# Attention inside a four-layer graph kernel: reciprocals and value products share one PSUM bank, scores rotate over three

### What does this kernel compute?

```python
def _L2_gnn_ref(h, W, adj):                    # h: 32 x 256 x 128, W: 128 x 384
    qkv = h @ W
    qkv = qkv.reshape(Bn, Nn, 3, H, HEAD_DIM).transpose(2, 0, 3, 1, 4)
    q, k, v = (qkv[0], qkv[1], qkv[2])
    mask = jnp.where(adj == 0, -jnp.inf, 0.0)
    scores = jnp.einsum('bhid,bhjd->bhij', q, k) / np.sqrt(HEAD_DIM) + mask
    attn = jax.nn.softmax(scores, axis=-1)
    out = jnp.einsum('bhij,bhjd->bhid', attn, v)
    return out.transpose(0, 2, 1, 3).reshape(Bn, Nn, OUT_DIM)

x = _layernorm(x + _L2_gnn_ref(x, L2_gnn_W, adj), axis=-1)
```

### What was edited?

The turned reciprocals of a batch and its value products now share bank 2, a half each, for both batches of a pair. So PE may turn the reciprocals of a batch only after DVE has multiplied those of the batch before (`av_c`, where it was `rc_c`), and ACT copies the turned reciprocals out only after the value products have been written too (`av`, where it was `rc_t`). Bank 7 goes to the scores: units 0 to 7 of a pair use banks 3, 4, 3, 4, 7, 3, 4, 7. The scores of a unit wait for the maximum of the unit that last used its bank: 3 units back for most, 2 back for units 2 and 3, 5 back for unit 4.

```diff
+        S_BANK = {2: 3, 3: 4, 4: 7, 5: 3, 6: 4, 7: 7, 0: 3, 1: 4}
+        S_BACK = {j: next(n for n in range(1, 9) if S_BANK[(j - n) % 8] == S_BANK[j]) for j in range(8)}
+        rc_bank, av_bank = bank[2][:, 0:N], bank[2][:, N:2 * N]
...
                         for h in range(2):
-                            ins = dve.tensor_tensor_reduce(pr(j0)[:, h * N:(h + 1) * N], bank[3 + j0 % 2][:, h * N:(h + 1) * N],
+                            ins = dve.tensor_tensor_reduce(pr(j0)[:, h * N:(h + 1) * N], bank[S_BANK[j0]][:, h * N:(h + 1) * N],
...
                         dve.wait_ge(s["av"], 2 * t3 + (b + 1))
                         dve.wait_ge(s["rc_c"], 2 * t3 + (b + 1))
-                        dve.tensor_tensor(o, bank[2][:, b * N:(b + 1) * N], o, ALU.mult).then_inc(s["av_c"], 1)
+                        dve.tensor_tensor(o, av_bank, o, ALU.mult).then_inc(s["av_c"], 1)
...
-                        act.wait_ge(s["rc_t"], 2 * t3 + (b + 1))
-                        act.activation(att_out[:, cols(t3, W)][:, b * N:(b + 1) * N], bank[7][:, b * N:(b + 1) * N],
+                        act.wait_ge(s["av"], 2 * t3 + (b + 1))
+                        act.activation(att_out[:, cols(t3, W)][:, b * N:(b + 1) * N], rc_bank,
                                        ACT.Copy).then_inc(s["rc_c"], 1)
...
-                        if j0 >= 2 or past(t0, 1):
-                            pe.wait_ge(s["mx"], 8 * t0 + (j0 - 1))
-                        o = bank[3 + j0 % 2]
+                        if j0 >= S_BACK[j0] or past(t0, 1):
+                            pe.wait_ge(s["mx"], 8 * t0 + (j0 - S_BACK[j0] + 1))
+                        o = bank[S_BANK[j0]]
...
                         pe.wait_ge(s["rc_b"], 2 * t3 + (b + 1))
                         if b or past(t3, 1):
-                            pe.wait_ge(s["rc_c"], 2 * t3 + b)
+                            pe.wait_ge(s["av_c"], 2 * t3 + b)
                         for r in range(2):
-                            ins = pe.transpose(bank[7][:, b * N + r * P:b * N + (r + 1) * P], rc_r(b, r), ident[:, :])
+                            ins = pe.transpose(rc_bank[:, r * P:(r + 1) * P], rc_r(b, r), ident[:, :])
                         ins.then_inc(s["rc_t"], 1)
...
-                        if b or past(t3, 1):
-                            pe.wait_ge(s["av_c"], 2 * t3 + b)
                         for m in range(NB):
                             for head in range(HEADS):
...
-                                ins = mm(bank[2][head * DH:(head + 1) * DH, b * N:(b + 1) * N]
+                                ins = mm(av_bank[head * DH:(head + 1) * DH, :]
```

### What did one profiled run look like?

One profiled execution on the slowest core, in us unless ns is written; L12 is line 12 of the kernel. 1 busy time (PEld: TensorE's weight loads), 2 busy tenths in 40 slices (PEclk: granted clock), 3 DMA queues, 4 the chain that ended last, 5 costly groups with the idle time before them and its releaser, 6 DMA issues.

```text
span 874.3 us, 16915 instructions
## 1 busy us (share of the span) xinstructions
PE 808.0 (92%) x4890; PEld 626.3 (72%) x4890; DVE 676.9 (77%) x1648; ACT 643.7 (74%) x1473; POOL 210.6 (24%) x266
## 2 busy tenths in 40 slices
PE   7998998988999999999998778999999998999995
PEld 6984337888778889998785226666666674598895
DVE  4878795766698988877668966888888886666784
ACT  3656595555798877867554577999999997858697
POOL 5620001110000202000005715445544530106400
PEclk8999998999999999999999798999999999999998
DMA  5350001000000000000000007466555630000023
GB/s 145 97 223 0 1 0 49 1 0 1 25 0 1 25 1 1 1 1 1 1 0 1 0 17 174 110 136 133 129 116 127 144 73 0 1 1 2 15 84 97
DMA packets 37797, 42.26 MB, mean 48 GB/s; under 512 B 5360, under 2 KB 23920, under 8 KB 37232
## 3 DMA queue, kind: packets, MB, share of 16 engines
q1 hardware_dynamic: 36320, 41.17, 18.7%
q10 hardware_dynamic: 1296, 0.42, 0.3%
q0 software_dynamic: 128, 0.00, 0.0%
HBM read 12.21 MB, written 4.19 MB: 19 GB/s over the span
## 4 chain that ended last, share of the span: by engine, by line
PE 53%; DVE 17%; ACT 17%; issue 9%; SPq 1%; ACTq 1%; DMA 1%; DVEq 0%
PE bank L1179 51%; ACT ring L1076 7%; DVE ring L728 2%; ACT hl_hi L1013 2%; PE bank L1428 1%; DVE ring L797 1%; ACT y_hi L1033 1%; ACT spl L1109 1%; DVE ring L763 1%; DVE hl_lo L773 1%; ACT att_out L1092 1%; ACT ring L994 1%; DVE hl_hi L771 1%; DVE pts L815 1%; SPq L402 1%
## 5 line engine op out<-in xcount | busy, mean ns | idle before, releaser
L1056 ACT ACTIVATE ring<-bank,bl 128x512 f32<-128x512 f32 (+1 forms) x252 | 153.4, 652 | 53.5 <-PE bank L1179 52.5
L1076 ACT ACTIVATE ring<-ring,den 128x256 f32<-128x256 f32 x256 | 127.5, 502 | 15.2 <-DVE den L797 15.1
L797 DVE CUSTOM_DVE_ANT_0 ring<-bank,mbias 128x256 f32<-128x256 f32 x256 | 96.3, 419 | 27.6 <-PE bank L1179 27.5
L1179 PE MATMUL bank<-hl_hi,w_hi 128*128 128x512 f32 (+1 forms) x252 | 93.4, 370 | 0.5 <-DVE hl_lo L773 0.5
L1179 PE MATMUL bank<-hl_lo,w_hi 128*128 128x512 f32 (+1 forms) x252 | 93.3, 370 | 0.0
L1179 PE MATMUL bank<-hl_hi,w_lo 128*128 128x512 f32 (+1 forms) x252 | 93.2, 370 | 0.0
L516 POOL CAST stk<-spl 32x1024 fp32r<-32x1024 f32 x64 | 66.1, 1033 | 78.5 <-DVE spl L833 69.0
L1428 PE MATMUL bank<-ident,ring 128*128 128x128 f32 x512 | 79.2, 278 | 4.6 <-DVE pts L815 1.7
L1179 PE MATMUL bank<-stk 128*128 128x256 f32 x256 | 72.5, 366 | 7.8 <-DVE den L797 6.0
L1179 PEld LDWEIGHTS bank<-stk 128*128 128x128 f32 x256 | 41.2, 193 | 36.8 <-DVE den L797 20.6
L1428 PEld LDWEIGHTS bank<-ident,ring 128*128 128x128 f32 x512 | 58.4, 142 | 11.5 <-DVE pts L815 7.3
(11 more groups left out here) (235 smaller groups left out, 2243.8 us busy)
## 6 DMA issues: line engine op xcount, KB each, us to landing
stk<-spl SPq DMA_DIRECT2D x192, 128.0 KB, 2.4
ring<-in_x_tok SPq DMA_DIRECT2D x32, 128.0 KB, 2.3
X<-in_x_feat SPq DMA_DIRECT2D x4, 1024.0 KB, 8.7
out_x<-ring SPq DMA_DIRECT2D x32, 128.0 KB, 1.8
ring<-in_wih_t SPq DMA_DIRECT2D x4, 256.0 KB, 2.6
ring<-in_whh_t SPq DMA_DIRECT2D x4, 256.0 KB, 2.9
adjs<-in_adj SPq DMA_DIRECT2D x1, 256.0 KB, 2.9
adjt<-in_adj_t SPq DMA_DIRECT2D x1, 256.0 KB, 3.1
```

What stands on the lines that cost most here:

```text
L797: ins = dve.tensor_tensor_reduce(pr(j0)[:, h * N:(h + 1) * N], bank[3 + j0 % 2][:, h * N:(h + 1) * N], mbias[:, r, h, :], -1.0, -NEG, ALU. ...
L1056: act.activation(ring[:, 2 * gate + u, 0:width], bank[2 * gate + u][:, 0:width], ACT.Tanh if gate == 2 else ACT.Sigmoid, bias=bl[:, p - 1, ...
L1076: ins = act.activation(pr(j0)[:, h * N:(h + 1) * N], pr(j0)[:, h * N:(h + 1) * N], ACT.Exp, scale=-1.0, bias=den[:, j0, h:h + 1], accum_ou ...
L1179: return pe.matmul(o, l, r, start=first, stop=last)
```

### How fast was the old version?

| what | before |
|---|---|
| time, median of 3 runs | 875.22 us (873.67 to 878.62) |
| profiled execution: its own time / its span | 876.13 us / 874.3 us |
| mean granted TensorE clock | 0.978 of full speed |
| busy over the whole span | PE 92%, weight loads 72%, DVE 77%, ACT 74%, POOL 24% |
| attention and the layernorm passes beside it | about 520 to 740 us of the span |
| attention's steady state | one pair of batches every 12.45 us (the value products of one pair's second batch start at 620.65 us, the next pair's at 633.10 us) |

### What was expected?

ACT's waits for DVE's maxima, 0.90 us per pair over 16 pairs, bounded any gain at 14 us. The gain counted was 0.33 us x 16 = 5.2 us; 875.2 - 5.2 = 870.0 us, range 863 to 876 us.

### Did it help?

Change in run time: +0.23%.

| what | before | after |
|---|---|---|
| time, median of 20 runs each | 876.38 us (873.67 to 878.62) | 878.22 us (875.64 to 881.10) |
| ratio to before | | 1.0023, 95% interval 1.0014 to 1.0033 |
| profiled execution: its own time / its span | 876.13 / 874.3 us | 878.90 / 877.1 us |
| mean granted TensorE clock | 0.978 | 0.981 |
| PE busy, 580 to 710 us | 123.50 us | 117.98 us |

The changed kernel is slower by 0.23%, some 2 us; 870.0 us had been forecast. The interval of the ratio lies clear of 1. The mean of ten pairs is the time between two starts of a second batch's value products, over ten: 570.86 to 695.35 us before, 571.16 to 695.71 us after.

A forecast was written before the change was run, and what follows sets the result against it.

The forecast's parts named there:

- the change adds and removes no work and moves waits: Whole kernel: the work stays the same; PE's score loads lose nearly all of their 1.5 us wait for maxima per pair.
- those copies as what still limits PE: PE's transposes: 6.1 us of waits for DVE's copies remain, so PE can't lead DVE by more than about two steps.
- that 0.41 us once a pair: Scores behind the value products, at 628.49 us: they start 0.41 us late, counted as gain once per pair.
- 0.33 us of it a pair: Gain counted per pair from the 0.41 us, less a little for steps that hit the copies: 5.2 us over 16 pairs.
- The path that the forecast laid through this place: Loop from scores 0.41 us late through DVE's 0.52 us idle, its copy and PE's next work to ACT's 0.64 us wait.
- ACT's waits for maxima, 0.90 us a pair: Steady attention: ACT, the fullest engine, waits 0.90 us per pair for DVE's maxima, bounding any gain at 14 us.
- the shared bank costs nothing: Bank 2: value products lie about 2 us before ACT's copy, and PE's turning of reciprocals came just behind DVE's multiply.
- The slower case that the forecast named: PE, released early, waits 0.3 us for DVE's multiply at both batches of a pair: 880 us; chance of slower 0.08.

### Why was the forecast wrong?

The main cause of the outcome is this: the third bank for the scores gains nothing, because in the steady part PE's next instruction behind the scores needs a copy by DVE that comes no earlier; and the bank that was shared to free it costs time once, after the last pair: 0.83 us in the rows of the profile, and between 1 and 2 us by the times. With the sharing alone, scores on two banks, the kernel took 877.42 us, ratio 1.0019 (1.0006 to 1.0032), against 1.0023 (1.0014 to 1.0033) for the whole change; with the last of 32 batches taken off the shared bank it took 876.42 us, ratio 1.0004 (0.9995 to 1.0013).

**That the change adds and removes no work and moves waits: right.** The scores' weight loads waited 15.8 us for maxima in 130 us before and 6.5 us after, and the weight loads of the transposes waited 6.1 us for DVE's copies before and 15.7 us after. The forecast had even named those copies as what still limits PE, and then did not apply it to the sum.

**The step that failed: that 0.41 us once a pair, ahead of the scores behind the value products, was lateness that a third bank would take away.** That row is an idle time of the weight loader. The value products had started at 627.50 us and ran 1.07 us, to 628.57 us, and the matmuls of those scores, at 628.50 us, had no idle time before them: PE was busy throughout. The scores of that step depend on a maximum three units back in the changed kernel, where it was two, and the row stood there unchanged, 0.41 us at 628.83 us with the same releaser beside it. So the label named the last semaphore that had come, not what the loader was held by. The forecast took 0.33 us of it a pair, which over 16 pairs is 5.3 us (it says 5.2); measured, the pair got 0.006 us longer. With half of the value products left out, the scores started 0.81 us behind the start of the products where it had been 1.00 us. The Trainium skill, "Perfetto Trace Analysis", section "Per-instruction lifecycle: what the profiler-reported window actually captures", says of TensorE that weight loads can be pulled ahead of matmuls in flight. The trace agrees that the loader runs ahead: the loads of a batch's 16 value products fill 0.59 us from 627.49 us on and their matmuls 1.07 us, and the 0.41 us is most of that difference.

**The path that the forecast laid through this place stands in the rows, but nothing on it was the third bank's to shorten.** In the kernel before, DVE is busy from 623.30 us, where it had waited 1.21 us for scores, to the end of its copy, begun at 625.95 us. PE's transposes, at 626.69 us, start just behind that copy, and PE is then busy without a gap through the value products, the scores at 628.50 us and V to the scores at 630.09 us, for which DVE waits 0.52 us. DVE's next copy releases PE's next transposes, and behind the value products, Q and scores DVE waits 1.21 us again, at 635.75 us. This chain comes back to its start after 12.45 us. The scores whose wait the third bank loosens, at 626.09 us, lie beside it, and so does DVE's multiply.

**The one place where PE really was idle for a maximum.** Once a pair the scores' matmuls waited 0.42 us, at 626.09 us. The third bank took that away: they moved up 0.66 us against what stood around them. The transposes behind them need DVE's copy in either kernel, so PE stood idle 0.78 us there instead. The pair took 12.449 us before and 12.455 us after, over ten pairs. A bank more in one ring is worth what it lets the next instruction of the same engine do, and here that was nothing.

**That ACT's waits for maxima, 0.90 us a pair, bound the gain and that loosening PE would get at them: only the bound stood.** The larger, 0.64 us, did not end with scores that came late: DVE had no idle time between its copy at 625.95 us, the multiply, the subtraction and the maximum at 627.48 us that ACT waited for. With the multiply cut to 8 columns that wait fell to 0.39 us, and the pair stayed at 12.445 us. With half of the value products left out it stayed 0.64 us, and the pair fell by 0.07 us. With both, the pair fell by 0.34 us to 12.113 us, and the kernel took 0.9925 (0.9908 to 0.9941) of its time. From this a second loop is inferred beside the one through PE: ACT's exponentials and DVE's series between them. The order of the rows fits it, but which instructions close each loop was not measured one by one. There is a rival for the second: with half of the value products left out, PE's scores too stood idle 0.17 us for the maximum at the end of that series, and with both cuts that wait was gone. Whether a third score bank gains something once the value products are shorter was not run.

**That the freed bank would have done better elsewhere was not forecast, and it hardly does.** Given to the transposes, which wait for DVE's copies, it brought the pair to 12.418 us, where it was 12.454 us with the bank idle, and the whole to 1.0002 (0.9989 to 1.0015) of the time before: at best it makes up for the longer end.

**That the shared bank costs nothing: right as far as the times show for 31 batches, wrong for the last.** The forecast checked the new waits in the steady pattern, where the value products lie about 2 us ahead of ACT's copy, and there they cost nothing. After the last pair there is no other work to fill them. The turned reciprocals waited for the multiply of the batch before (PE idle 1.21 us for 0.62 us), and ACT's copy waited for the value products, so the last multiply started at 729.85 us for 728.66 us: 0.83 us more than the 0.36 us by which that run was late already. Some of that lateness says nothing of the shared bank, for the kernel before with only its multiply narrowed was 0.27 us late at 571 us too. With the last batch on banks of its own the multiply started at 728.86 us. The slower case that the forecast named, a loss of 0.3 us in each batch against the multiply, did not occur.

**What stays open.** The last batch is worth 1.7 us by the ratios (0.0019 of 876 us, with intervals that allow less than half of it and more than one and a half times it), and 0.83 us of it stands in the rows; where the rest comes from isn't known. In the profile of the changed kernel the granted clock was 0.66 from 730 to 735 us and four matmuls took 3.51 us for 1.95 us, which is 1.56 us more. The Trainium skill, "Perfetto Trace Analysis", section "Matmul Optimizations", says that the matmul engine's power follows its utilization, so that matmuls should run back to back. The rows here go only part of the way with that: the same longer end had 1.00 in the profile with the sharing alone, and the kernel with the narrow multiply, whose end is the old one, had 0.68. Whether the longer idle time makes the fall more frequent is open: the mean granted clocks of the runs do not show it, with medians of 0.981 in 20 runs of the changed kernel, 0.983 in 11 with the sharing alone and 0.981 in 30 of the kernel before.

### What carries over to other kernels?

Before a buffer ring is made longer, take the next instruction of the engine that waits at it and ask what that one waits for; if it is a result that comes no earlier, the wait only moves. Read a stall of TensorE in the matmul rows: here an idle weight loader beside busy matmuls was not lost time. Where buffers are merged because the steady pattern hides the new order, look at the last round by itself, where nothing hides it, and give that round separate buffers. And where one cut moves a wait but not the time, try two cuts together before the wait is called harmless: two limits can be as good as equal.

The Trainium skill, "Perfetto Trace Analysis", section "Matmul Optimizations", advises to leverage all eight PSUM banks. This case did not gain by it: with bank 7 idle the kernel stood at 1.0019, with bank 7 given to the scores at 1.0023 and to the transposes at 1.0002 of the time before.

### What did the runs show of the hardware?

- The releaser that a row names for the weight loader can be unrelated to its idle time: the same 0.41 us behind the value products is put down to DVE's maximum in the kernel before (628.49 us) and to nothing visible ("issue") in the one with the narrow multiply (628.74 us), with the matmuls busy in both.
- The granted clock in the idle stretch behind the attention fell in some profiles and not in others of nearly the same rows: between 730 and 735 us it was 0.66 in the changed kernel and 0.68 with the narrow multiply, and 1.00 in the kernel before, with the sharing alone and with the last batch apart. PE had been idle 1.85 and 1.11 us in the first two, and 1.36, 1.85 and 1.35 us in the others, so the length of that idle time alone does not tell them apart. The first four matmuls of 512 columns took 3.51 and 3.65 us there, most of it at the lower clock (0.50), and 1.95 or 1.96 us at the higher. With both cuts, where this place comes sooner, the clock was 0.74 from 725 to 730 us.
- With half of the value products left out, the pairs alternate between 12.31 and 12.45 us. The kernel's code holds two pairs in one round of its loop; what of it costs the 0.14 us was not looked into.
